# Two 32-expert layers written out tile by tile instead of as loops over pairs of tiles

## The chip, the cores and the metric

One core of a Trainium2 chip. The metric is the time of one execution on the device in microseconds. Three runs of the kernel before gave 2517.58, 2518.14 and 2522.74 us; the median is 2518.14 us.

## What is computed

Sixteen sequences of 512 tokens of 128 channels go through six residual layers, each on the layer norm of its input. Cut to what matters:

```python
x = x + 0.5 * L0_ffn(layernorm(x))     # 4 experts, each token to one
x = x + L0_attn(layernorm(x))
x = x + 0.5 * L0_ffn(layernorm(x))
x = x + 0.5 * L1_ffn(layernorm(x))     # 32 experts
x = x + L1_attn(layernorm(x))          # 16 heads with rotary positions
x = x + 0.5 * L1_ffn(layernorm(x))

def L1_ffn(x):                         # expert_sel 32x128, keys 32x128x64, values 32x64x128
    gates = sigmoid(einsum('nd,ed->ne', x, expert_sel))
    gate_full = the 4 largest gates of a token, 0 elsewhere
    scores = relu(einsum('nd,edf->nef', x, keys)) * gate_full[:, :, None]
    return einsum('nef,efv->nv', scores, values)
```

The 32-expert layer is computed for all experts: the gates that were not chosen are zero.

## The kernel before

The six layers are phases 0 to 5, with a barrier between them; the 32-expert layers are phases 3 and 5, the rotary attention is phase 4. A tile is one sequence of 512 tokens, and x stays in SBUF. Every engine has a program of its own, written out by hand, and they meet by semaphores that count up over a phase: a wait for tile t is for a value such as t * 16 + fb.

In a 32-expert layer (function ffn1 on TensorE, ScalarE and VectorE, low_parts on GpSimd) the 2,048 hidden units are 16 blocks of 128, counted by fb. For each block TensorE forms the scores in three matmuls (L1696 to L1698: the operands are split into a high and a low part). VectorE takes relu and multiplies by the gates in one instruction (m, L1376). ScalarE rounds m to the high part (hi, L825), and VectorE, or GpSimd for the blocks of POOL_FB, subtracts it for the low part (lo, L1049 or L681). Four blocks behind, TensorE multiplies hi and lo by the values into one PSUM bank. The blocks with fb a multiple of 4 wait for a gate chunk as well: first for the scores (L1373), then for the chunk (L1375).

The next tile is made ready in between: GpSimd writes its normalised rows xn, TensorE transposes them (L1703) in block 0, ScalarE copies them to xnT, TensorE routes in block 2 (L1710), VectorE picks the four largest logits in blocks 3 to 5 (function top), and TensorE transposes the gates in block 8 (gateT, L1820). SyncE writes the gates to DRAM and reads them back, spread over partitions, as gate_rows: eight transfers of 512 KB per tile. In phase 3, GpSimd also collects the rows of the layer before for the tile two ahead. The result of a tile is transposed (L1859) and added to x (L1369).

In phases 3 to 5 the tiles are driven by over_tiles (L362) on TensorE, VectorE, ScalarE and GpSimd. It calls head, which does the first blocks of tile 0, then a loop of seven passes over a pair of tiles, and then the last two tiles as straight-line code. The body of a tile runs from block CUT = 5 to the end and does the first five blocks of the next tile. In the loop the tile number is a register, so wait values and addresses are computed by register instructions. two_more(t) tells whether there are two more tiles, which in the loop is always so:

```python
t0 = FIRST[ph]
head(t0, 0)
with eng.Fori(t0 // 2, t0 // 2 + PAIRS - 1) as pair:
    body(pair * 2, 0, True)
    body(pair * 2 + 1, 1, True)
body(t0 + TILES - 2, 0, True)
body(t0 + TILES - 1, 1, False)
```

Phase 4 uses the same function: TensorE forms scores of queries and keys (L1977), VectorE takes their maxima (L1545), TensorE forms them again shifted (L1988), ScalarE exponentiates (L976), TensorE multiplies by the values (L2001) and, once per tile, projects (L2035). SyncE has loops of its own in all three phases, not by over_tiles.

Of the kernel before, what the change touches and what calls it, by code (L numbers as in the profile page):

```python
# [20 lines left out]
TILES = BATCH  # L21
# [103 lines left out]
def macaron(nc, x_in, w, const, out):  # L125
# [9 lines left out]
    with whole:  # L135
# [226 lines left out]
        def over_tiles(eng, ph, head, body):  # L362

            t0 = FIRST[ph]
            head(t0, 0)
            with eng.Fori(t0 // 2, t0 // 2 + PAIRS - 1) as pair:
                body(pair * 2, 0, True)
                body(pair * 2 + 1, 1, True)
            body(t0 + TILES - 2, 0, True)
            body(t0 + TILES - 1, 1, False)  # L370

        def two_more(t):

            return not isinstance(t, int)

        def both(t):

# [10 lines left out]
        FFN1_PH = (3, 5)  # L388
# [215 lines left out]
        def _(pool):  # L604
# [57 lines left out]
            def low_parts(ph, m):  # L662
# [45 lines left out]
                def body(t, p, more):  # L708
                    for fb in range(CUT, FB1):
                        step(t, fb, two_more(t), p, two_more(t))  # L710
                        if ph == 3 and not more:
                            begin_attention(fb)
                    for fb in range(CUT if more else 0):
                        step(t + 1, fb, False, 1 - p, two_more(t))
# [79 lines left out]
            for ph in (3, 4, 5):  # L794
                if ph in FFN1_PH:
                    over_tiles(pool, ph, *low_parts(ph, ffn1_mem)[0:2])
                    if ph == 3:
                        pool.wait_ge(back[0], 64 * (TILES + 1))
                else:
                    def head4(t, p):  # L800
                        pool.memset(shift[:].bitcast(F32), 0.0).then_inc(sig(4, "zeroed"), 1)
                        for b in range(2):
                            pool.memset(v_cols[b][:, :, :, HD + 1:VC], 0.0)
                            last = pool.memset(v_cols[b][:, :, :, HD:HD + 1], 1.0)
                        last.then_inc(sig(4, "zeroed"), 1)
                        rstd_of(4)(t + 1, 1 - p)
                        apply_norm4(t + 1)
                        ahead4(t + 1, 1 - p)

                    def body4(t, p, more):  # L810
                        if two_more(t):
                            rstd_of(4)(t + 2, p)
                            apply_norm4(t + 2)
                            ahead4(t + 2, p)
                        if not more:
                            low_parts(5, ffn1_mem)[2]()

                    over_tiles(pool, 4, head4, body4)
                barrier(pool, ph + 1)
# [3 lines left out]
        def _(act):  # L823
# [63 lines left out]
            def ffn1(ph):  # L887
# [29 lines left out]
                def body(t, p, more):  # L917
# [11 lines left out]
                    else:  # L929
                        y_out(t)  # L930
                over_tiles(act, ph, head, body)

            def attention0():
# [1298 lines left out]
```

## Time and profile before

| | |
|---|---|
| median of three runs | 2518.14 us |
| profiled execution | 2519.28 us |
| its span | 2517.5 us |
| instructions in the span | 39112 |
| TensorE busy | 2251.8 us |
| VectorE busy | 1990.8 us |
| ScalarE busy | 1298.5 us |
| GpSimd busy | 955.5 us |

The span runs from the first to the last instruction; the rest of the profiled execution's own time lies around it. Matmuls are pipelined and their ends are modelled, so a busy TensorE is not one at its peak. A weight load (PEld) runs beside the matmul before it. Phase 3 runs from about 690 to 1135 us, phase 4 to 2106 us, phase 5 to the end. In the chain of waits, "issue" is time in which an engine waited for nothing that the profile shows, and a q behind an engine's name is its instruction queue (register, branch and wait instructions). Packets of kind instruction in the list of DMA queues are the engines' own code being fetched.

### The profile page before, as it was taken

Reading aid. Unit: us, or ns where it says so; the run is one execution under the profiler, and the core shown is the slowest. Engines: PE = TensorE matmul, PEld = TensorE weight load, DVE = VectorE, ACT = ScalarE, POOL = GpSimd, SP = SyncE. Lnnn points to the kernel's source line nnn. Section 1 sums busy time; section 2 is a strip of 40 time slices with the busy share of each in tenths; the row PEclk is TensorE's granted clock in tenths of the full one; section 3 lists DMA queues with packets and bytes.
Section 4 is the critical chain, followed back from the end, with each engine's and each line's share of the span. In section 5 each row is a group of like instructions: output and inputs, shape, how many; then the busy total and the mean of one; then the engine's idle time right before and its main releaser. Section 6 shows DMA issues by size and latency. Waiting matters only on the chain.

```text
span 2517.5 us, 39112 instructions
## 1 busy us (share of the span) xinstructions
PE 2251.8 (89%) x11234; PEld 1567.3 (62%) x11234; DVE 1990.8 (79%) x4650; ACT 1298.5 (52%) x1907; POOL 955.5 (38%) x849
## 2 busy tenths in 40 slices
PE   4499587859679999986999999999999998999999
PEld 3367366647567777763555555555555555788877
DVE  5588588748669999966888888888888885888887
ACT  1088333248534444432666666666666664444444
POOL 5600566510157777752211111211112203565654
PEclk9999655669889999997999999999999999999999
DMA  7144111034268889861221121121111214889897
GB/s 176 67 157 135 47 31 37 26 126 152 83 145 178 182 173 186 171 137 58 63 69 58 55 61 56 55 60 58 55 59 55 67 43 92 177 178 188 176 188 154
DMA packets 141318, 266.47 MB, mean 106 GB/s; under 512 B 19347, under 2 KB 22422, under 8 KB 140950
## 3 DMA queue, kind: packets, MB, share of 16 engines
q1 hardware_dynamic: 132790, 247.99, 40.9%
q0 software_dynamic: 8416, 17.25, 2.6%
q8 instruction: 38, 0.62, 0.1%
q14 instruction: 74, 0.61, 0.1%
HBM read 213.26 MB, written 54.31 MB: 106 GB/s over the span
## 4 chain that ended last, share of the span: by engine, by line
PE 59%; DVE 12%; issue 10%; ACT 7%; DMA 6%; POOL 2%; another core or an unknown queue 2%; SPq 1%; POOLq 0%; DVEq 0%; ACTq 0%
PE ps L1977 11%; PE ps L2001 9%; PE ps L1988 8%; PE ps L1696 8%; PE ps L1698 7%; PE ps L1697 7%; DMA gate_rows<-gates_dram 4%; DVE m L1376 2%; ACT g L852 2%; PE ps L1710 1%; ACT g_hi L825 1%; DVE xnT_hl L1049 1%; DVE g_lo L1049 1%; ACT xnT L825 1%
## 5 line engine op out<-in xcount | busy, mean ns | idle before, releaser
L1545 DVE TENSOR_REDUCE shift<-ps 128x1 fp32r<-128x512 f32 x1024 | 663.7, 684 | 158.5 <-PE ps L1977 140.0
L976 ACT ACTIVATE prob<-ps 128x1024 f32<-128x1024 f32 x512 | 509.8, 1025 | 361.9 <-PE ps L1988 355.0
L825 ACT ACTIVATE hi<-m 128x512 fp32r<-128x512 f32 x512 | 318.9, 631 | 421.3 <-DVE m L1376 421.0
L681 POOL TENSOR_TENSOR lo<-m,hi 128x512 fp32r<-128x512 f32 x256 | 342.4, 1340 | 302.8 <-ACT hi L825 302.3
L1977 PE MATMUL ps<-k_pad,q_st 128*128 128x512 f32 x1024 | 402.0, 434 | 19.3 <-DVE shift L1545 13.1
L1376 DVE SCALAR_TENSOR_TENSOR m<-ps,gate_rows 128x512 f32<-128x512 f32 x512 | 334.9, 680 | 88.3 <-PE ps L1698 53.0
L1977 PEld LDWEIGHTS ps<-k_pad,q_st 128*128 128x128 f32 x1024 | 179.4, 190 | 263.6 <-DVE shift L1545 230.2
L1988 PE MATMUL ps<-q_sh,k_pad 128*128 128x512 f32 x1024 | 330.2, 404 | 0.0
L2001 PE MATMUL ps<-prob,v_cols 128*32 128x512 f32 x2048 | 272.7, 605 | 1.2 <-ACT o_raw L825 0.8
L1049 DVE TENSOR_TENSOR lo<-m,hi 128x512 fp32r<-128x512 f32 x256 | 209.6, 819 | 16.6 <-ACT hi L825 0.2
L1696 PE MATMUL ps<-hi,vals_hl 128*128 128x512 f32 x512 | 209.8, 410 | 0.8 <-DVE lo L1049 0.5
L1696 PE MATMUL ps<-xnT_hl,keys_hl 128*128 128x512 f32 x512 | 208.8, 408 | 0.9 <-POOLq L382 0.9
L1988 PEld LDWEIGHTS ps<-q_sh,k_pad 128*128 128x128 f32 x1024 | 184.9, 189 | 30.4 <-ACT prob L976 2.0
L1697 PE MATMUL ps<-lo,vals_hl 128*128 128x512 f32 x512 | 203.2, 397 | 0.0
L1698 PE MATMUL ps<-hi,vals_hl 128*128 128x512 f32 x512 | 203.1, 397 | 0.0
L1697 PE MATMUL ps<-xnT_hl,keys_hl 128*128 128x512 f32 x512 | 202.9, 396 | 0.0
L1698 PE MATMUL ps<-xnT_hl,keys_hl 128*128 128x512 f32 x512 | 202.8, 396 | 0.0
L825 ACT ACTIVATE xnT<-ps 128x512 f32<-128x512 f32 x96 | 56.8, 591 | 251.5 <-PE ps L1703 95.7
L612 POOL TENSOR_SCALAR var_eps<-meanvar 128x4 f32<-128x4 f32 x48 | 11.1, 232 | 405.4 <-DVE meanvar L1604 316.8
L1049 DVE TENSOR_TENSOR g_lo<-g,g_hi 128x512 fp32r<-128x512 f32 x152 | 105.2, 692 | 40.9 <-ACT g_hi L825 35.5
L633 POOL TENSOR_TENSOR rope<-rope 128x512 f32<-128x512 f32 x32 | 41.1, 1284 | 243.7 <-DVE rope L1344 243.7
L852 ACT ACTIVATE g<-ps,w_blk 128x512 f32<-128x512 f32 x152 | 104.4, 687 | 26.9 <-PE ps L1698 25.4
(215 smaller groups left out, 3974.3 us busy)
## 6 DMA issues: line engine op xcount, KB each, us to landing
gate_rows<-gates_dram SPq DMA_DIRECT2D x256, 512.0 KB, 6.5
w_blk<-w_dram SPq DMA_DIRECT2D x38, 514.5 KB, 3.7
q_st<-q_dram SPq DMA_DIRECT2D x64, 256.0 KB, 2.7
k_pad<-k_dram SPq DMA_DIRECT2D x256, 50.0 KB
k_dram<-qk_hl SPq DMA_DIRECT2D x48, 256.0 KB
q_dram<-qk_hl SPq DMA_DIRECT2D x48, 256.0 KB
x_blk<-sorted_x SPq DMA_DIRECT2D x38, 256.0 KB, 3.6
sorted_y<-yb_rows SPq DMA_DIRECT2D x38, 256.0 KB, 2.0
```

The costliest lines, as they stand in the source:

```text
L681: pool.tensor_tensor(m["lo"][:, s], m["m32"][:, s], m["hi"][:, s].bitcast(F32), ALU.subtract).then_inc(sig(ph, "lo_pool"), 1)
L825: return act.activation(o, i, ACT.Copy)
L976: act.activation(prob[:, h % HP, 2 * half:2 * half + 2, :], ps[:, b0:b0 + 2, :], ACT.Exp, scale=SCALE).then_inc(sig(ph, "prob"), 1)
L1049: return dve.tensor_tensor(o, a, b, ALU.subtract)
L1376: dve.scalar_tensor_tensor(out=m["m32"][:, fb % RING1], in0=wide(h1_bank[fb]), scalar=0.0, in1=m["gate_rows"][p][:, fb], op0=ALU.max, op1= ...
L1545: dve.tensor_reduce(shift[:, g % 2, b, c:c + 1], wide(PASS1 + b % 2), AXX, ALU.max, negate=True).then_inc(sig(ph, "qmax"), 1)
L1696: pe.matmul(dst, w_hi, x_hi, start=start, stop=False)
L1697: pe.matmul(dst, w_hi, x_lo, start=False, stop=False)
L1698: return pe.matmul(dst, w_lo, x_hi, start=False, stop=stop)
L1977: pe.matmul(wide(PASS1 + b % 2), q_st[:, g % 2, b * P:b * P + P], k_pad[:, HPG * g + j], start=True, stop=True).then_inc(sig(ph, "s1"), 1)
L1988: last = pe.matmul(wide(PASS2 + j), k_pad[:, HPG * g + j, kb * P:kb * P + P], q_sh[:, g % 2], start=True, stop=True)
L2001: last = pe.matmul(ps[rows(j), OB, :], v_cols[p][:, kb, HPG * g + j], prob[:, h % HP, j], start=(kb == 0), stop=(kb == BLK - 1))
```

## The change

For phases 3 and 5, over_tiles calls head and then the body of all sixteen tiles with a Python number in place of the register. Phase 4 keeps the loop. two_more now also answers for such numbers.

```diff
             t0 = FIRST[ph]
             head(t0, 0)
+            if ph in FFN1_PH:
+                for t in range(TILES):
+                    body(t0 + t, t % 2, t < TILES - 1)
+                return
             with eng.Fori(t0 // 2, t0 // 2 + PAIRS - 1) as pair:
                 body(pair * 2, 0, True)
                 body(pair * 2 + 1, 1, True)
...
         def two_more(t):
 
-            return not isinstance(t, int)
+            return not isinstance(t, int) or t % TILES + 2 < TILES
```

What stands in a row on VectorE at the border of a pair in phase 3, at the end of a tile's block 4, before (names in brackets are semaphores; ISA and REGISTER_ALU are register instructions, some of which wait):

```order
L1329 MATCH_REPLACE taken<-top,logit 128x32 [waits route_steps_3]
L1329 MATCH_REPLACE taken<-top,logit 128x32 x3
L1369 ISA [waits y_rows_3]
L1369 SCALAR_TENSOR_TENSOR x<-ps,x 128x512
L366 REGISTER_ALU
L366 COMPARE_AND_BRANCH
L1376 SCALAR_TENSOR_TENSOR m<-ps,gate_rows 128x512 [waits h_3]
L1049 TENSOR_TENSOR lo<-m,hi 128x512 [waits hi_3]
```

and now, four lines further down in the file:

```order
L1333 MATCH_REPLACE taken<-top,logit 128x32 [waits route_steps_3]
L1333 MATCH_REPLACE taken<-top,logit 128x32 x3
L1373 SCALAR_TENSOR_TENSOR x<-ps,x 128x512 [waits y_rows_3]
L1380 SCALAR_TENSOR_TENSOR m<-ps,gate_rows 128x512 [waits h_3]
L1053 TENSOR_TENSOR lo<-m,hi 128x512 [waits hi_3]
```

The operations and their waits are in the same order; the branch is gone, and so are the register instructions.

VectorE at a tile's block 0 in phase 3, whose m waits for the scores (h_3) and for the first gate chunk (gate_in0), before:

```order
L1049 TENSOR_TENSOR lo<-m,hi 128x512 [waits hi_3]
L1373 ISA
L1375 ISA [waits h_3]
L1376 SCALAR_TENSOR_TENSOR m<-ps,gate_rows 128x512 [waits gate_in0]
L1373 REGISTER_ALU
L1376 SCALAR_TENSOR_TENSOR m<-ps,gate_rows 128x512 [waits h_3]
L1049 TENSOR_TENSOR lo<-m,hi 128x512 [waits hi_3]
```

and now:

```order
L1380 SCALAR_TENSOR_TENSOR m<-ps,gate_rows 128x512 [waits h_3] x2
L1053 TENSOR_TENSOR lo<-m,hi 128x512 [waits hi_3]
L1380 SCALAR_TENSOR_TENSOR m<-ps,gate_rows 128x512 [waits gate_in0,h_3]
L1380 SCALAR_TENSOR_TENSOR m<-ps,gate_rows 128x512 [waits h_3]
L1053 TENSOR_TENSOR lo<-m,hi 128x512 [waits hi_3]
```

The wait for the scores stood on a register instruction, behind which another one stood ahead of the wait for the chunk; now both waits are for constants.

## Rows read from the trace of the kernel before

**Rows 1.** The page: busy time, share of the span, instructions of each engine.
```profile
PE 2251.8 (89%) x11234; PEld 1567.3 (62%) x11234; DVE 1990.8 (79%) x4650; ACT 1298.5 (52%) x1907; POOL 955.5 (38%) x849
```

**Rows 2.** The chain of waits in order of time (start, duration, what): routing of tiles.
```profile
868.15 1.08 PE ps L1710 x8
893.52 1.08 PE ps L1710 x8
...
2193.32 1.08 PE ps L1710 x8
...
2442.10 1.08 PE ps L1710 x8
```

**Rows 3.** Busy time by window: length, then each engine, clock, DMA share, GB/s.
```profile
2244.10:2268.70 24.60, 24.60 (x117) 19.77 (x116) 21.80 (x51) 11.89 (x21) 14.46 (x12) 1.00 0.88 183
```

**Rows 4.** Waits of TensorE's weight loads, 740 to 1070 us: total, times, longest.
```profile
PEld ps L1696 <- DVE lo L1049: 6.5, 26, 0.6
PEld ps L1710 <- ACT xnT L825: 6.5, 11, 0.6
...
PEld ps L1696 <- POOL lo L681: 4.3, 13, 0.3
```

**Rows 5.** The same, 2170 to 2468 us.
```profile
PEld ps L1710 <- ACT xnT L825: 6.8, 12, 1.1
```

**Rows 6.** Busy time by window: the last tile of phases 3 and 5.
```profile
1074.20:1097.30 23.10, 23.10 (x105) 18.66 (x104) 18.84 (x42) 10.87 (x19) 11.73 (x10) 1.00 0.84 171
2470.00:2493.10 23.10, 23.10 (x105) 18.70 (x104) 18.93 (x42) 11.04 (x19) 10.36 (x8) 1.00 0.87 182
```

**Rows 7.** The chain of waits: the first and the last of six pieces in phase 4.
```profile
1325.19 3.03 issue
...
1910.78 2.71 issue
```

**Rows 8.** The chain of waits, 1438 to 1448 us: VectorE's queue.
```profile
1442.47 0.07 DVEq L366
```

**Rows 9.** Busy time by window: three tiles of phase 4, from projection to projection.
```profile
1264.80:1322.50 57.70, 57.70 (x325) 33.67 (x324) 48.66 (x89) 36.83 (x43) 11.04 (x10) 1.00 0.19 61
1322.50:1382.20 59.70, 58.08 (x326) 33.73 (x326) 48.67 (x90) 36.93 (x43) 11.04 (x10) 1.00 0.19 58
...
1439.90:1499.20 59.30, 58.04 (x325) 33.72 (x324) 48.60 (x90) 36.85 (x43) 11.04 (x10) 1.00 0.19 59
```

**Rows 10.** DMA queues, 1326.2 to 1443.3 us: packets, MB, share of 16 engines.
```profile
q1 hardware_dynamic: 3840, 6.88, 19.4%
q14 instruction: 5, 0.04, 0.1%
```

**Rows 11.** DMA queues, 1181 to 1326 us.
```profile
q8 instruction: 7, 0.11, 0.3%
```

**Rows 12.** The chain of waits, 911 to 920 us: block 0 of a tile.
```profile
916.51 0.01 issue
916.52 0.05 DVEq L1375
...
917.01 0.69 DVE m L1376
```

**Rows 13.** DMA queues, 1442.5 to 1453.6 us.
```profile
q14 instruction: 3, 0.02, 0.6%
```

**Rows 14.** Busy time by window from the jump on; VectorE is the third engine.
```profile
1442.54:1453.50 10.96, 9.70 (x58) 5.54 (x51) 8.46 (x18) 5.49 (x7) 0.00 (x0) 1.00 0.15 45
...
1442.54:1544.30 101.76, 100.50 (x562) 58.47 (x555) 84.41 (x157) 63.20 (x73) 18.26 (x17) 1.00 0.17 51
```

**Rows 15.** DMA queues, 1074.2 to 1097.3 us: the last tile of phase 3.
```profile
q8 instruction: 1, 0.02, 0.3%
q14 instruction: 1, 0.01, 0.1%
```

## The prediction

> **What bounds the kernel now.** I read the page first: TensorE is busy for 89% of the span and VectorE for 79% [rows 1]. Shares do not say what 28 tiles of loop code lose, so each of the three looped layers was read by itself.
>
> In the 32-expert layers a tile takes 25.37 us in the first (893.52 less 868.15) and 24.88 us in the second (2193.32 to 2442.10 is ten tiles) [rows 2]. How little of this is waiting shows in the busy time: one tile of the second layer has 24.60 us of TensorE work in a window of 24.60 us [rows 3]. What the weight loads wait for is listed by cause: over 13 tiles of the first layer for the low parts (6.5 us from VectorE and 4.3 us from GpSimd) and for the transposed tile ahead of the router (6.5 us), the three largest [rows 4]; over 12 tiles of the second layer for the tile ahead of the router alone, 6.8 us [rows 5]. Much of a late weight load hides under the matmul that still runs. Nothing is seen at the jump itself: the last tile, which is straight-line code in the kernel before too, takes 23.1 us in the first layer and in the second, TensorE busy throughout [rows 6]; it has no routing of a next tile in it.
>
> The rotary attention between them, which the diff doesn't touch, is where a jump shows. The chain of waits has pieces named "issue" of 3.03 to 2.71 us, one per pair of tiles, six in all [rows 7]. The second, from 1442.54 on, follows VectorE's branch of line 366, the end of the loop [rows 8]. A tile with the jump in it takes 59.70 us the first time and 59.30 us then, one without 57.70 us, and TensorE is busy without a gap in the latter [rows 9]. In the pair shown five packets of kind instruction land on queue 14 and none on queue 8 [rows 10]; in the first pass there were seven on queue 8 [rows 11]. So VectorE fetches its loop anew in each pass and TensorE keeps its own.
>
> **The change, part by part.** *Loop code to straight line.* Seven passes over a pair plus two tiles become sixteen tiles, on TensorE, VectorE, ScalarE and GpSimd; SyncE keeps its loops. No arithmetic, transfer, semaphore or buffer is changed. What goes is a compare-and-branch per pair (costed at nothing: no idle time stands at it in these layers) and the register work ahead of waits and addresses.
>
> Where that work costs something is at block 0 of a tile, whose two waits are both on registers. TensorE ends the scores at 916.51, and VectorE's first product starts at 917.01, 0.50 us later, through two register steps [rows 12]; after it ScalarE rounds that product, copies the transposed tile, and the router waits for the copy. At straight-line code I expect 0.1 us there, so 0.4 us comes off the path on which the router's weight loads wait. The low parts and the normalised tile gain less, since VectorE and GpSimd are late by their own work. The most that can go is the tile less TensorE's own work of about 24.7 us (24.60 us for 117 matmuls [rows 3], and 118 in a tile whose records are all there): 0.67 us in the first layer and 0.18 us in the second; the least is nothing. 14 tile periods lie in each loop. I take three quarters of the first, 0.5 us, as the router is one of three causes and the only one cut for certain: 14 x 0.5 = 7.0 us, between 0 and 9.4. In the second layer the router is the sole cause, so 0.15 us of 0.18: 2.1 us, between 0 and 2.5.
>
> In the second layer a chain through the gates (GpSimd apart, all engines and SyncE's transfers) returns once per tile, and its transfers are not touched. It holds register steps on VectorE too, so it shortens by more than TensorE can use; TensorE is then late next.
>
> *Where the attention loop comes to lie.* Straight-line code is longer, and all of VectorE's code behind it moves. As built, 2,204 VectorE instructions stand ahead of the attention loop before, and 2,902 now (a match-and-replace counted as two, as it executes): 698 more. The loop itself has 336 in both. Code comes in packets: between the jump at 1442.54 and 1453.50, where the third packet arrives [rows 13], VectorE does 18 operations that the view counts, and 157 until 1544.30, where the fifth does [rows 14]; with the register steps and waits that it leaves out, these are 38 and 294 instructions of the loop. So two packets are 256 and one holds 128, one is asked for as the previous one is entered, and the loop starts 38 to 46 instructions ahead of a packet's end (the sequencer reads up to some eight ahead). It touches 46 + 128 + 128 + 34 instructions: four packets, and the one fetched ahead is a fifth. 698 is five packets and 58, so now the loop starts 12 to 20 instructions into a packet and ends at 348 to 356 of 384: three packets, and the one ahead is a fourth. If VectorE keeps four, nothing is fetched again and all six stalls go. TensorE's first pass fetched seven, of twice the size, and kept them with the packet it began in [rows 10, 11]; five on VectorE don't stay. Three with one ahead lie between what is seen to stay (its loop of 183 in the first expert layer, two or three packets) and what is not; I take it that they stay.
>
> The worth is the tile with a jump less one without: 2.0 us for the first and 1.6 us for each of the five others [rows 9], so 2.0 + 5 x 1.6 = 10.0 us. It lies between 0 (they do not stay) and the whole of the six pieces, 16.6 us [rows 7], if the tile without a jump is now making up for the one before it; its TensorE has no gap, so I take the lower figure. ScalarE's attention loop (168 instructions) moves by 214 to touch two or three packets, where it touched two; by the same count it stays.
>
> *Fetching the straight line.* The 698 instructions are twelve added tiles of 58, so the 28 tiles stream some 13 packets on VectorE. Tile 15 of the first layer, straight-line already, had one packet on either queue in its 23.1 us [rows 15] and TensorE no gap [rows 6], so I cost them at nothing: a packet is asked for 128 instructions ahead, some two tiles. If that cover were gone, each would cost what a jump does, 2.7 us.
>
> **Sum.** 7.0 + 2.1 + 10.0 = 19.1 us. The profiled execution took 2519.28 us (its span of 2517.5 and 1.8 around it), which makes 2500.2; the median of the runs shown, 2518.14, is 1.14 us lower, so I predict 2499.0 us.
>
> **A rule that speaks against it.** The rows show that a loop of 336 VectorE instructions does not stay. The Trainium skill, Runtime: NRT & Kernel Launch, section "Instruction fetch mechanics", says that only a window of two pages is held and that a taken branch out of it has to fetch. With packets of 128 as pages, a loop of 336 never fits, wherever it lies, and the sum by this rule would be the 9.1 us of the expert layers alone. TensorE speaks against it: its loop touched seven packets and queue 8 was silent afterwards. The same section puts an engine's memory at 32 KiB, 128 KiB on TensorE; by that figure and packets of 8 KB (five are 0.04 MB [rows 10]) four would stay, and the forecast holds.
>
> **Rivals.**
> 1. *The attention loop is fetched again wherever it lies* (a window of fewer than four packets, or a packet's border other than I count by over 28 instructions). For it: VectorE's loops that stay have at most 183 instructions. Against it: TensorE's window. Only the expert layers gain: 2518.1 - 9.1 = 2509.0 us. 24%.
> 2. *The expert layers give nothing*: the low parts and the gates' transfers are late next, and TensorE waits as long as now. For it: VectorE is busy for 21.80 us of a tile of 24.60 us [rows 3], and nothing is idle at the jump. Against it: the 0.50 us of [rows 12]. 2518.1 - 10.0 = 2508.1 us. 9%.
> 3. *Neither*: the change does nothing that counts, 2518 us. 7%.
> 4. *Slower: straight-line code is fetched too late.* The place is every border of a packet on VectorE in the two layers, about 13, at 2.7 us each: 35 us, 2553 us, or 2534 us beside the gains above. It decides from the point at which a packet takes longer than the two tiles, 50 us, in which VectorE goes through the one before. For it: the DMA engines are busy for 0.88 of a tile [rows 3]. Against it: the first pass through the attention crosses borders of packets on TensorE [rows 11] and on VectorE, and the six pieces [rows 7] stand at jumps alone. 5%.
>
> **How the numbers follow.** The forecast, gains in all three layers, has 55%; its own range is 2489.6 (16.6 + 9.4 + 2.5 off) to 2506. Rivals 1 and 2 lie at 2508 to 2512. 2489 to 2512 leaves out the third and the fourth rival, 12%, and some 6% at the ends. About 0.2%, 5 us, is what a measurement of this kernel tells from no change. Faster than 2513.1: the forecast and nearly all of rivals 1 and 2, 86%. Within 0.2%: the third and the rest, 9%. Slower: 5%.
>
> **What would show it.** In the changed kernel's attention: no "issue" wait of 2.7 us at the loop's line, tiles all of 57.7 us, and no packet on queue 14 in a pair after the first; if five are still there, rival 1 holds. In the expert layers: tiles of 24.9 and 24.7 us, the first product of a tile within 0.1 us of its scores, and little wait ahead of the router; if the waits for low parts have grown by what the router's lost, rival 2. "Issue" waits on VectorE inside the expert layers would be rival 4. The forecast is wrong if the expert layers together give under 3 us, or the attention under 6 us or over 13 us.

## The result and the profile after

The changed kernel takes 2517.01 us (median of 20 runs, 2510.93 to 2521.3), the kernel before 2520.22 us beside it (20 runs): a ratio of 0.9985, with a 95% interval of 0.9978 to 0.9992. That is 3 us less, where 19.1 us had been forecast; 2517 lies outside the range of 2489 to 2512.

Where the time went shows by phase, in the one profiled execution of each kernel. A phase is taken here from one drain of TensorE's queue to the next, as the trace records them.

| us | all before the first layer | first expert layer | attention | second expert layer |
|---|---|---|---|---|
| before | 672.6 | 461.0 | 972.5 | 407.4 |
| changed | 674.4 | 462.1 | 963.0 | 412.8 |
| difference | +1.8 | +1.1 | -9.5 | +5.4 |
| forecast | 0 | -7.0 | -10.0 | -2.1 |

The first column is code that the change doesn't touch; the same phases end between 669.2 and 674.4 us in all the runs below but two that add work there (e10, e14), so its 1.8 us is one execution against another. The other three columns add up to -3.0 us, about what the medians show. The first expert layer takes 459.4 to 462.9 us in all these runs, with loops 460.6 us on average of eight and with TensorE in a straight line 461.9 us on average of seven, so its 1.1 us lies within what one execution differs from another.

The page of the changed kernel: busy time of each engine, and further down the two queues that fetch code (packets, MB, share of 16 engines). Busy times are those of [rows 1].

```profile
PE 2252.6 (90%) x11234; PEld 1569.5 (62%) x11234; DVE 1992.3 (79%) x4650; ACT 1297.4 (52%) x1907; POOL 951.8 (38%) x849
...
q8 instruction: 59, 0.97, 0.2%
q14 instruction: 61, 0.50, 0.1%
```

**The attention.** Busy time by window, three tiles of it, as in [rows 9] (length, then PE, PEld, DVE, ACT, POOL, granted clock, DMA share, GB/s):

```profile
1267.40:1325.20 57.80, 57.80 (x325) 33.67 (x324) 48.69 (x89) 36.86 (x43) 11.01 (x10) 1.00 0.20 61
1325.20:1383.00 57.80, 57.80 (x326) 33.70 (x325) 48.75 (x90) 36.94 (x43) 11.02 (x10) 1.00 0.19 60
1440.70:1498.40 57.70, 57.70 (x325) 33.66 (x324) 48.67 (x90) 36.84 (x43) 11.02 (x10) 1.00 0.19 60
```

The tiles of 59.70 and 59.30 us are gone. The DMA queues over the six later passes of the loop, 1327.8 to 2028 us:

```profile
q1 hardware_dynamic: 23184, 41.56, 19.2%
q8 instruction: 1, 0.02, 0.0%
```

There is no line for queue 14, which carried five packets in a single pair before [rows 10]; the one packet on queue 8 is TensorE's, for what follows the loop.

**The first expert layer.** Waits of TensorE's weight loads, 740 to 1070 us (total, times, longest), against [rows 4]:

```profile
PEld ps L1714 <- ACT xnT L829: 9.4, 13, 1.5
PEld ps L1700 <- DVE lo L1053: 6.1, 26, 0.3
PEld ps L1707 <- issue: 5.2, 12, 0.4
PEld ps L1700 <- POOL lo L685: 3.2, 12, 0.3
```

The wait ahead of the router, which was to shrink, grew from 6.5 to 9.4 us (5.4 to 7.7 us in the kernels below with loops in this layer). The chain of waits has the routers 25.35 us apart, 25.37 before [rows 2]:

```profile
869.66 1.08 PE ps L1714 x8
895.01 1.08 PE ps L1714 x8
```

**The second expert layer.** Waits of three engines, 2170 to 2468 us, against [rows 5]:

```profile
PEld ps L1714 <- ACT xnT L829: 12.1, 12, 2.0
...
PE ps L1714 <- ACT xnT L829: 6.8, 12, 1.5
...
DVE m L1380 <- DMA gate_rows<-gates_dram: 12.8, 12, 2.0
```

TensorE's weight loads waited 6.8 us for the router's tile before and wait 12.1 now; in e1, e2, e7 and e8 below, with loops in this layer, they wait 8.4 to 9.1 us, so part of the difference is one execution against another. Behind it stands the last row: VectorE waits 12.8 us for the gates, which SyncE's queue transfers. In the kernel before that was

```profile
DVE m L1376 <- DMA gate_rows<-gates_dram: 7.6, 12, 1.1
```

The code packets from 2170 to 2460 us in the changed kernel (packets, MB, share):

```profile
q8 instruction: 10, 0.16, 0.3%
q14 instruction: 10, 0.08, 0.1%
```

and in the kernel before:

```profile
q14 instruction: 1, 0.01, 0.0%
```

So in the straight line ten code packets of TensorE (16 KB each) and ten of the other engines (8 KB) pass in under twelve tiles. Two tiles stick out, 26.26 and 27.17 us from router to router. The chain of waits of the changed kernel ahead of the router between them:

```profile
2349.85 2.93 DMA gates_dram<-gateT
...
2353.79 6.94 DMA gate_rows<-gates_dram
...
2360.83 0.70 DVE m L1380
...
2361.55 0.63 ACT hi L829
2362.18 0.49 ACT xnT L829
...
2362.72 1.39 PE ps L1714 x8
2364.11 0.59 PE ps L1700
2364.70 0.43 PE ps L1701
```

The gates' write of 64 KB takes 2.93 us in place of 1.6; one code packet of queue 8 starts 0.42 us behind it. From there the lateness runs through the gates, VectorE and ScalarE to the router. TensorE stands still for 1.5 us ahead of it (the longest of its waits above), and its next matmuls take 0.43 us in place of 0.23. The windows say why (the third figure from the end is the granted clock):

```profile
2364.00:2366.00 2.00, 2.00 (x6) 1.61 (x6) 0.11 (x1) 0.41 (x1) 1.25 (x1) 0.50 1.07 213
2371.00:2387.00 16.00, 16.00 (x75) 12.92 (x74) 14.92 (x28) 7.19 (x12) 10.97 (x10) 1.00 0.66 143
```

Behind that wait the clock is at 0.50, 1.2 GHz of 2.4, for some 3 us: this late gate is paid for twice.

### The profile page after: what moved, and what is told of

Read it like the earlier page. It is cut to its first block, busy times and chain, and to the rows that moved or that the text cites. A ratio compares the mean times of both kernels' runs of the same rounds, so it can differ in the third digit from the quotient of the medians.

```text
span 2516.2 us, 36780 instructions
## 1 busy us (share of the span) xinstructions
PE 2252.6 (90%) x11234; PEld 1569.5 (62%) x11234; DVE 1992.3 (79%) x4650; ACT 1297.4 (52%) x1907; POOL 951.8 (38%) x849
## 4 chain that ended last, share of the span: by engine, by line
PE 47%; DVE 20%; issue 9%; ACT 9%; DMA 8%; another core or an unknown queue 2%; POOL 2%; SPq 1%; POOLq 0%; DVEq 0%; ACTq 0%
PE ps L1981 11%; PE ps L2005 9%; PE ps L1992 9%; DVE m L1380 6%; DMA gate_rows<-gates_dram 5%; PE ps L1700 4%; PE ps L1702 3%; PE ps L1701 3%; ACT hi L829 3%; DVE lo L1053 2%; ACT g L856 2%; DVE gate L1340 2%; PE ps L1714 1%; ACT g_hi L829 1%
```

## The experiments

The theory: the attention gained by where its loop lies among the code packets; the register steps were hidden and gave nothing; and TensorE's straight line costs time, as its code packets delay the gate transfers on the same DMA engines. The rival: without register steps the engines meet each other and the gates at other moments, and that costs. All results first (median and ratio to the kernel before with its 95% interval over all executions; us by phase from the profiled one alone):

| run | median | ratio | first layer | attention | second layer |
|---|---|---|---|---|---|
| e1 loops, VectorE's code moved by 58 | 2510.86 | 0.9954 [0.9941, 0.9967] | 460.4 | 963.1 | 408.2 |
| e2 first layer alone straight | 2510.8 | 0.9961 [0.9948, 0.9974] | 462.1 | 962.9 | 408.3 |
| e3 second layer alone straight | 2525.3 | 1.0023 [1.0014, 1.0032] | 460.6 | 972.4 | 412.4 |
| e4 all but TensorE straight | 2510.83 | 0.9961 [0.9948, 0.9974] | 461.5 | 962.7 | 409.7 |
| e5 TensorE alone straight | 2525.2 | 1.0017 [1.0008, 1.0025] | 462.7 | 972.9 | 411.4 |
| e6 changed, VectorE's code moved by 64 | 2524.82 | 1.0023 [1.0013, 1.0033] | 462.9 | 974.6 | 411.1 |
| e7 e1, 2 x 16 KB behind the first gate transfer | 2511.81 | 0.9968 [0.9959, 0.9978] | 460.8 | 963.1 | 408.5 |
| e8 e1, 2 x 16 KB behind the store | 2510.64 | 0.9963 [0.9949, 0.9978] | 460.0 | 962.9 | 408.8 |
| e9 changed, a tile is one packet | 2513.02 | 0.9968 [0.9956, 0.998] | 461.6 | 962.8 | 414.1 |
| e10 e9, moved by 140 | 2519.38 | 0.9993 [0.9984, 1.0003] | 459.5 | 962.7 | 410.3 |
| e11 e1, four more steps at block 0 | 2511.61 | 0.9964 [0.9951, 0.9978] | 460.0 | 962.5 | 410.6 |
| e12 e1, 2 x 16 KB ahead of the gates' write | 2539.46 | 1.0067 [1.005, 1.0084] | 462.9 | 963.0 | 439.4 |
| e13 e1, 2 x 512 bytes there | 2524.14 | 1.0015 [1.0006, 1.0025] | 459.4 | 962.8 | 423.4 |
| e14 e9, moved by 127 | 2520.94 | 1.0002 [0.9992, 1.0012] | 462.6 | 963.1 | 409.5 |

**e1: the place of the attention loop alone.**

```diff
+            pad = sem("pad")
+            for _ in range(58):
+                dve.sem_inc(pad, 1)
             moments0(0)
             moments0(1)
```

> All loops as in the kernel before; 58 semaphore increments that nobody waits for are put into VectorE's idle time at the start, so that the attention loop of 336 VectorE instructions begins early in a code packet and touches three instead of four. If where the loop lies is all that the change did for the attention: the attention falls from 972.5 us to 963.0 (as in the changed kernel), the two expert layers stay at 461.0 and 407.4, about 9.5 us less in all (ratio 0.996). Rival (the attention got faster by something else of the straight-line code): attention 972.5 us, five packets a pair on queue 14, no difference in all.

The attention fell to 963.1 us with every loop kept, and the whole by 9.4 us: as expected. It is the fastest kernel here, faster than the changed one by 6 us.

**e6: the same place taken back.** The changed kernel, with the same lines and 64 in place of 58.

> The changed kernel with 64 semaphore increments in VectorE's idle time at the start, so that its attention loop touches four code packets again. If the place in the packets is the whole cause: attention 972.5 us instead of 963.0, five packets a pair on queue 14, expert layers 462 and 413 as in the changed kernel: about 2526.5 us, slower than the kernel before by 6 us. Rival (the straight-line layer ahead of it helps the attention in another way): attention 963, about 2517 us.

The attention is back at 974.6 us and the whole at 2524.82. (It is 2.1 us over the kernel before; TensorE's granted clock is 0.50 for some 3 us of it, from 1801 us on; the kernel before has no such stretch in its loop.) Its chain of waits has the six pieces of [rows 7] again, of which the first and the last are

```profile
1327.64 2.77 issue
...
1914.68 2.75 issue
```

and the DMA queues of one pair, 1444 to 1560 us, show the five packets:

```profile
q14 instruction: 5, 0.04, 0.1%
```

Moved into three packets the loop stays, moved into four it is fetched anew; what stands ahead of it, loops or a straight line, doesn't matter.

**e2 and e3: one layer each.** The condition on the two phases is cut to one of them.

```diff
-            if ph in FFN1_PH:
+            if ph == 3:
```

> Only the first expert layer in straight-line code; the second keeps its loops. Theory 'stream' (the straight line gains nothing but delays the gates by its code packets): first layer 462 us (461.0 before), attention 963 (moved as in the changed kernel), second layer 407.4: about 8.5 us less. By the prediction's term for register steps the first layer would be 454 and the whole 16.5 us less.

> Only the second expert layer in straight-line code; the first keeps its loops, so the attention loop lies where it lay before. Theory 'stream': first layer 461.0, attention 972.5, second layer 412.8, so 5.4 us slower than the kernel before. Rival (the second layer was slow in the changed kernel only because of what came before it, the attention's end or the first layer): second layer 405 to 407.4 and no loss.

Both came out so: 462.1, 962.9 and 408.3 us in e2, 460.6, 972.4 and 412.4 in e3. The second layer is slow by its own straight line, and the first gives nothing.

**e4 and e5: TensorE against the others.** TensorE's call of `over_tiles` gets a parameter that keeps its loops (e4), or the other three keep theirs (e5).

```diff
-        def over_tiles(eng, ph, head, body):
+        def over_tiles(eng, ph, head, body, straight=True):
...
-            if ph in FFN1_PH:
+            if straight and ph in FFN1_PH:
...
-                over_tiles(pe, ph, head, body)
+                over_tiles(pe, ph, head, body, straight=False)
```

> As the changed kernel, but TensorE keeps its loops in both expert layers, so that its 16 KB code packets (one per tile, queue 8) are gone; VectorE, ScalarE and GpSimd stay in straight-line code. Theory 'stream': no tile of 26 us in either layer, first layer 460.5 to 461, second 406 to 409, attention 963: 9 to 11 us less than the kernel before. Rival 'timing' (without register steps VectorE, ScalarE and GpSimd meet each other and the gate transfers at other moments, and that is what costs): second layer still 412 to 413, about 4 us less in all.

> The other half of the experiment before: TensorE alone in straight-line code in both expert layers, VectorE, ScalarE and GpSimd looped. Theory 'stream' (TensorE's 16 KB code packets, one per tile, delay the gates): two tiles near 26 to 27 us in the second layer where the packet falls within 3 us of the gates' write, second layer 411 to 413, first layer 461.5 to 462.5, attention 972.5 (VectorE's code is where it was): 4 to 7 us slower than the kernel before. Rival 'timing' (the missing register steps of the other engines cost it): second layer 407 to 409, no difference in all.

In e5 all but the first layer (462.7) lies within the expectation. In e4 the attention and the whole do, but the layers, 461.5 and 409.7 us, lie 0.5 and 0.7 us above it, and there are tiles of 26.1 to 26.2 us near the start of each, as the kernel before has one of 26.13 and one of 26.43. The one in the second layer has a packet of TensorE's looped code, which still fetches four a layer, 0.46 us behind the gates' write. Without TensorE's straight line the change is worth 9.5 us, all of it the attention's; TensorE's straight line alone costs 4.5 us. That is against the rival: e4 has no register steps on VectorE, ScalarE and GpSimd, and neither gain nor loss by it that the median shows (e1, with all of them, is 9.4 us below the kernel before).

**e11: the price of the steps at block 0.**

```diff
                 def step(t, p, fb, more, before=None, two_on=False):
+                    if fb == 0 and before is not None:
+                        for _ in range(4):
+                            dve.sem_inc(pad, 1)
```

(with 46 in place of 58 increments at the start, so that the attention loop lies as in e1)

> The kernel of e1 with four more sequencer instructions on VectorE (semaphore increments that nobody waits for) ahead of the waits of block 0, in every tile but the first of both expert layers; VectorE's attention loop lies as in e1. Theory 'hidden' (register steps run while VectorE still does the low part ahead of them, 0.6 us): first layer 460 to 461, second 408 to 409, no difference to e1. By the prediction's term, in which two register steps on this path cost 0.5 us a tile, four more would cost about 1 us a tile: first layer some 474 us.

The first layer takes 460.0 us, 460.4 in e1, where the prediction's term would have made it 474: four more sequencer instructions there cost nothing. The second takes 410.6, 1.6 us above the expectation; about 1 us of that stands in two tiles behind a gates' write that a code packet of TensorE's loop delayed (below), the rest is not explained. In the median the whole differs from e1 by 0.75 us.

**e7 and e8: 16 KB more per tile.** Two packets of 16 KB, from memory to memory, issued by SyncE in 14 tiles of the second layer, in e7 behind the first gate transfer and in e8 behind the tile's store. The edit of e7:

```diff
                         sp.dma_start(rows, src).then_inc(gate_in[c], 16)
+                        if more and c == h == 0:
+                            sp.dma_start(spare.rearrange("o a d -> o (a d)"), sorted_y[0:128, :].rearrange("(o a) d -> o a d", o=4)[0:4:2].rearrange("o a d -> o (a d)")).then_inc(extra, 16)
```

> The kernel of e1 (all loops, VectorE's code moved), with one more transfer per tile in 14 tiles of the second expert layer: two rows of 16 KB that nobody uses, issued by SyncE right behind the first of the eight gate transfers, so that two DMA engines carry 16 KB more ahead of the rest of the first gate chunk, as a code packet does. Theory 'stream' (what counts is when the packet falls): the first chunk lands 1.0 to 1.3 us later in every tile, the router follows, and the second layer takes 420 to 440 us instead of 408 (the upper end if TensorE's clock falls after each wait). Rival (16 KB more in a tile do nothing, the cost of the straight line has another cause): 408 to 410.

> The same 2 x 16 KB per tile, issued behind the store of the tile, some 9 us after the gates' write, when the first chunk has landed. Theory 'stream': 408 to 411 us for the second layer, as the later chunks have time to spare. Rival (it is the bytes, whenever they come, that cost): as much as with the transfer at the head.

e7 missed: 408.5 us. The packets started 5.4 to 6.1 us behind the gates' write, when the first gate transfer was nearly through (its last share landed at 6.1 to 6.7 us in e1), and the first chunk was complete at 8.5 to 9.1 us, as without them (8.5 to 9.4 in e1). In e8 they did not start 9 us behind the write, as expected, but 0.8 to 2.1 us ahead of the next tile's, and took 0.61 us each, so they were through before it. So 32 KB in a tile cost nothing as such, here or in e8. Whether they cost something at the gates' write was still open.

**e9, e10 and e14: moving the code packet.** TensorE's code in a tile of the second layer is filled up from 234 to 256 instructions, so that a packet is asked for at the same place of each tile; e10 and e14 have 140 and 127 increments more ahead of TensorE's program.

```diff
                     if more and fb == 8:
                         gateT(ph, t + 1)
+                    if ph == 5:
+                        for _ in range(2 if fb % 3 == 0 else 1):
+                            pe.sem_inc(pe_pad, 1)
```

> The changed kernel with 22 semaphore increments added to TensorE's code in every tile of the second expert layer, so that a tile has 256 instructions, one code packet, instead of 234, and the packet is asked for at the same place of every tile. By the first packet of that layer in the changed kernel this place is 2 us behind the router, some 13 us behind the gates' write. Theory 'the moment counts': no tile over 25.6 us, second layer 409 to 411 us instead of 412.8. Rival (TensorE's packets cost the same whenever they come, about 0.3 us a tile): 412 to 414.

> As the run before, with 140 more increments in TensorE's idle time at the start of the program, so that the packet is asked for some 116 instructions later in every tile, at about the gates' write. Theory 'the moment counts': in nearly every tile the gates' write or the first chunk lands 0.4 to 1.5 us late, tiles of 25.6 to 27 us throughout, second layer 416 to 436 us. Rival as before: 412 to 414, as in the run before.

> As e10, with 127 in place of 140 increments ahead of TensorE's program. In e10 the packet moved by 3.7 us only, from 14.8 to 11.1 us behind the gates' write, as by 12 instructions, so a move by a whole 128 seems to show nothing; by that 127 move it by some 101 to 115 instructions, to 0 to 3 us behind the next tile's gates' write. Theory 'the moment counts': first chunk at 9.0 to 10 us in most tiles, tiles of 25.4 to 27 us, second layer 415 to 430 us. Rival (the packet's moment does not matter): 410 to 414.

e9 put the packet 14.8 us behind the gates' write in every tile, as meant. Its profiled execution has 414.1 us in the second layer, above the expectation, by two tiles of 26.9 us in which an 8 KB packet of queue 14 came 7.2 and 6.8 us behind the write (in the second of them the granted clock was 0.50 for some 3 us); its median is 8.2 us below the kernel before, where the changed kernel's is 3.2. e10 and e14 missed their aim: the packet came at 10.7 to 11.8 us, just ahead of the router, in all but the first and the last tiles, and met no gate transfer that the router waits for. Their second layers take 410.3 and 409.5 us, the shortest of the kernels with TensorE in straight-line code (411.1 to 412.8 with the packet wandering). Their increments at the start were not hidden and cost the first phase 8 us, which the median contains. So a packet at a harmless moment gives back about half of the loss in the traces of e10 and e14 and none in e9's; in the medians, with those 8 us taken off, it is three quarters or more. That a packet at the gates' write costs time, these three did not show.

**e12 and e13: 16 KB at the gates' write.** The transfer of e7 stands ahead of the gates' write, with rows of 16 KB in e12 and of 512 bytes in its control e13.

```diff
+                if more:
+                    sp.dma_start(spare.rearrange("o a d -> o (a d)"),
+                                 sorted_y[0:128, :].rearrange("(o a) d -> o (a d)", o=4)[0:4:2]).then_inc(extra, 16)
                 sp.dma_start(gates_dram[q], m["gateT"][:]).then_inc(gate_out, 16)
```

> The kernel of e1 (all loops, VectorE's code moved) with two rows of 16 KB that nobody uses, moved by SyncE right ahead of the gates' write in 14 tiles of the second expert layer, so that two DMA engines are busy with 16 KB when the gates' write comes. Its control is the next run, which issues the same two rows of 512 bytes. Theory 'the moment counts': beside the control the gates' write lands 0.8 to 1.3 us later in every tile (it was 2.0 to 2.4 us in place of 1.25 where a code packet fell 0.5 us behind it), and the second layer is 10 to 25 us longer than the control's. Rival (16 KB on two of sixteen DMA engines do nothing): the same as the control.

> The control of the run before: two rows of 512 bytes ahead of the gates' write. What remains is the time that SyncE takes to issue one more transfer on the path of the gates, 0.35 to 0.65 us a tile, of which all or nearly all reaches the router: second layer 412 to 418 us under either theory.

The control took 423.4 us, more than expected: issuing the transfer holds the gates up by 0.67 us, and a tile is 0.9 us longer. Against it e12 takes 16.0 us more, 1.14 us for each of 14 tiles on average, within what was expected. The gates' write and its landing in e12, 2170 to 2460 us,

```profile
gates_dram<-gateT SPq DMA_DIRECT2D x11, 64.0 KB, 2.4
```

and in e13:

```profile
gates_dram<-gateT SPq DMA_DIRECT2D x12, 64.0 KB, 1.7
```

TensorE's waits, 2170 to 2468 us, in e12 and then in e13:

```profile
PE ps L1719 <- ACT xnT L831: 15.8, 11, 1.9
```

```profile
PE ps L1719 <- ACT xnT L831: 11.4, 10, 1.9
```

Busy time and clock from 2180 to 2460 us, in e12 and then in e13:

```profile
2180.00:2460.00 280.00, 264.85 (x1184) 213.09 (x1183) 219.81 (x505) 120.52 (x212) 148.42 (x123) 0.95 0.80 167
```

```profile
2180.00:2460.00 280.00, 268.46 (x1246) 215.85 (x1245) 234.86 (x544) 128.20 (x227) 153.00 (x127) 0.99 0.83 173
```

The write lands 0.7 us later, a little less than the 0.8 that was the least expected, and more waiting goes with a lower clock, 0.95 for 0.99. TensorE's waits in the rows above account for 4.4 of the 16.0 us (15.8 less 11.4). By the two clocks about 28 of the 280 us ran at 0.50 in e12 and 6 in e13; a matmul takes 0.43 us there in place of 0.23, so the clock makes up some 10 us, an estimate. Two packets at the wrong moment delay the whole tile, and by this estimate most of the price comes by the clock.

**All traces together.** In e12 the packets stood ahead of the write in the write's own queue, while code comes by queues of its own. That a code packet does the same, the gates' writes of all kernels but e12 and e13 show, 32 in each of 14 traces. With no code packet from 2 us ahead of a write's issue to 3 us behind it, the write took 1.58 to 1.62 us to its landing (306 writes). A packet of queue 8 started 0.42 to 0.55 us behind the issue of seven writes, and all seven took 2.5 to 3.1 us. Of those with a packet at another moment two more took over 2 us: 3.35 us in e3 (queue 8, 1.36 us behind) and 2.07 us in e6 (queue 14, 0.73 us behind); other packets of queue 8 that started 1.2 to 1.4 us behind a write left it at 1.6 to 1.7.

In the second layers of the changed kernel, e3, e5 and e6, the tiles that begin with a write delayed by queue 8, and the tile after each, together take 3.3, 4.2, 1.9 and 2.2 us more than at 25.04 us apiece, the mean of undisturbed tiles. These layers are 4.5, 4.2, 3.2 and 2.8 us over the 408.2 us that loops take there. So such writes account for more than half of the loss, and in e3 for all of it.

In the second layer of the twelve traces without moved data (from 2150 us on), tiles between two gates' writes take 25.04 us on average where no code packet starts from 0.9 us ahead of the first write to 8.3 us behind it (91 tiles, 2% of them over 25.6 us), 25.31 us with one of queue 14 alone (43 tiles, 16%), and 25.77 us with one of queue 8 (16 tiles, 38%). In the first layer it is 25.36, 25.41 and 25.79 us. This count alone shows no cause; with the writes above and e12 against e13 it fits.

## Why the prediction failed, step by step

**The place of the attention loop** was right in mechanism and nearly in size: -9.5 us for the forecast 10.0, no "issue" piece, no packet on queue 14, tiles of 57.7 to 57.8 us. e1 and e6 show it in both directions. Rival 1 is out: a loop over three packets of 128 instructions stays. Its rule, in the Trainium skill, Runtime: NRT & Kernel Launch, section "Instruction fetch mechanics", is that a taken branch out of the current window of two pages must fetch. Read with a packet of 128 as a page, as the prediction read it, this doesn't agree with VectorE's loop, and the measurement decides. That section of the Trainium skill itself counts 256 instructions to a page. Two of those would hold 512, an estimate from it, and nothing that VectorE did here speaks against that; TensorE's loop does, as it touched seven packets of 16 KB [rows 11] and was not fetched again in the six later passes.

**The register steps at block 0**, 7.0 and 2.1 us, is the first step that failed: they gave nothing. The prediction put 0.50 us between the end of TensorE's scores and VectorE's first product to two register steps [rows 12]. The chain of waits names what came last by its records; that doesn't mean that VectorE was free. VectorE's own timeline in the kernel before shows what it did then (start, duration, instruction):

```profile
915.03 1.28 DVE L1376 SCALAR_TENSOR_TENSOR m<-ps,gate_rows 128x512 f32<-128x512 f32 x2
916.40 0.69 DVE L1049 TENSOR_TENSOR lo<-m,hi 128x512 fp32r<-128x512 f32 x1
917.01 1.28 DVE L1376 SCALAR_TENSOR_TENSOR m<-ps,gate_rows 128x512 f32<-128x512 f32 x2
```

and in the changed kernel, at the same place of the same tile:

```profile
916.49 1.27 DVE L1380 SCALAR_TENSOR_TENSOR m<-ps,gate_rows 128x512 f32<-128x512 f32 x2
917.87 0.69 DVE L1053 TENSOR_TENSOR lo<-m,hi 128x512 fp32r<-128x512 f32 x1
918.48 1.28 DVE L1380 SCALAR_TENSOR_TENSOR m<-ps,gate_rows 128x512 f32<-128x512 f32 x2
```

In both, block 0's first product (the last row) starts 0.61 us after a low part that VectorE was still at; the register steps ran beside it. Without them the chain of the changed kernel, ahead of the router at 920.36, goes through VectorE's work itself:

```profile
914.15 1.50 DVE lo L1053
915.65 0.92 DVE y_idx L1388
916.58 0.60 DVE m L1380
...
919.83 0.49 ACT xnT L829
...
920.36 1.08 PE ps L1714 x8
```

The ceiling of 0.67 us a tile was too high as well. It took TensorE's work of 24.7 us from a tile of the second layer, while in the first, in the kernel before, TensorE was busy for 25.20 of 25.37 us:

```profile
868.15:893.52 25.37, 25.20 (x117) 19.60 (x117) 23.09 (x53) 12.00 (x22) 18.52 (x17) 1.00 0.87 179
```

So rival 2, at a chance of 9%, was nearest for the layers ("the low parts and the gates' transfers are late next"), though it gave them no loss.

**Fetching the straight line**, costed at nothing, is the second step that failed, and the one that turned a sign. The prediction counted VectorE's 13 packets and asked whether VectorE would run dry. It left out TensorE, whose 234 instructions a tile are nearly a packet of 16 KB each: 14 packets in a layer for 4 before. And it asked only whether the fetching engine waits. None does; the gate transfers do, which the same DMA engines carry and on which the second layer's router depends. In the first layer two tiles of 25.98 and 26.22 us have a packet of queue 8 at 2.4 and 8.1 us behind the gates' write, but a loss of 1.1 us is within the spread there; the second lost 5.4 us in the profiled execution, 3.7 us as the mean of four such kernels (the changed one, e3, e5, e6: 411.9) against five with loops (the kernel before, e1, e2, e7, e8: 408.2; e11, with its added steps, took 410.6). The same section of the Trainium skill calls the crossing of a 16 KiB boundary "mostly hidden"; for the engine that fetches that agrees with the trace, for the gates' transfers beside it it doesn't (e5: 4.5 us slower).

That 2517 us lies next to the 2518 of rival 3, a change that does nothing, is a coincidence: a gain of 9.4 us (e1) and a loss of 6.2 us stand behind it. Rival 4 had the sign for the layers, but not the place: it let VectorE stall at 2.7 us a border, and no such "issue" piece is there.

What stays open: the second layer of e9's profiled execution, where 8 KB packets went with tiles 1.8 us longer than the mean, more than such a packet itself takes (0.3 to 0.6 us); why a packet some 1.3 us behind a write delayed it once and other times did not; and why 127 or 140 instructions moved the packet by only 3.4 to 3.7 us.

## What to carry to other kernels

Where a loop's code nearly fits what an engine keeps, its place among the code packets decides: count them, and move the loop by a few instructions in idle time before unrolling anything; 58 increments, without the change, gave 9.4 us where the change gave 3.2. When code is made straight, count the packets of every engine, the one with the most instructions first, and look for the short transfers on which a chain depends, since a packet of a fraction of a per cent of the traffic delays them when it comes at their moment. Before a register step, or anything else that the chain of waits lists as last, is taken for a cost, look whether the engine's own timeline is empty there; here it was not.

## What the hardware showed unexpectedly

A single 16 KB packet of code, started 0.42 to 0.55 us behind the issue of a 64 KB write, made it land 2.5 to 3.1 us behind it in place of 1.6, seven times out of seven. Two 16 KB packets of data ahead of the write made it land 0.7 us later, and the tile 1.14 us longer (e12, e13), while the same packets some 5.5 us behind the write cost nothing (e7). After a wait of 1.5 us TensorE's granted clock was 0.50 from 2364 to 2366 us and 1.00 again from 2367 us on; from 2116 us to that wait it had been 1.00.
